# The q, k, v tile is kept for the output projection, whose operands are loaded into it during attention

## The chip, the cores and the metric

One core of a Trainium2 chip runs the whole program in one launch. The metric is device time in microseconds (us), the median of the runs; lower is better. The engines are PE (TensorE, matmuls; PEld its weight loads), ACT (ScalarE), DVE (VectorE), POOL (GpSimd) and SP (SyncE, which here only issues DMAs). Each has its own instruction stream, and they are ordered by semaphores alone.

## What is computed

The input x has the shape 2 x 8 x 256 x 512 (batch B, channel C, feature H, width W). Four residual layers follow one another, each over a group-normalised input:

```
x = x + attention_block(groupnorm(x))     # L0
x = x + experts(groupnorm(x))             # L1: one two-layer MLP per channel
x = x + sphere_conv(groupnorm(x))         # L2
x = x + sphere_conv(groupnorm(x))         # L3
```

The change concerns the end of L0:

```
q, k = rope(split_heads(conv7(Wq x + bq))), ...     # v without rope
o = softmax(q k^T / sqrt(h)) v                      # 8 heads of 32, per batch and channel
y = conv1(einsum('bcgw,cfg->bcfw', o, Wo) + bo)     # Wo per channel; conv1 mixes the 8 channels
```

The projection with Wo has a 256 x 256 matrix for each channel; the 1 x 1 convolution then mixes the channels, and the residual x is added.

## The kernel before

All work is in fp32; products that must be exact enough are split into a high and a low part (fp32r) and take three matmuls.

`program` calls the stages one after the other. Each stage is a block: every engine gets its own list of instructions, and the block ends when all engines have reached its end. A `Scope` gives a stage its tiles and semaphores; when the scope closes, a further small block lets POOL clear its semaphores (`Scope.clear`).

The tile `Q` (128 partitions x 3 x 16 x 520) holds the convolved q, k and v of one batch: `Q[:, 0]` queries, `Q[:, 1]` keys, `Q[:, 2]` values, 16 planes each. A plane is one group g of attention: half of the features (128 rows, 4 heads) of one channel. For each batch, `conv_qkv` fills `Q` and `attention` runs 16 groups over it.

In `attention`:

- SP loads a rotated copy of the group's q and k (`swap`), up to four groups ahead, and stores the finished group (`store`, to the DRAM tensor `attended`). The order written out for SP is: four swaps, then for each g a swap of g + 4 and the store of g. At its end SP waits until all stores have landed (L678).
- POOL rotates a group (`rotate`, five operations, the last at L694, which counts `roped`) and divides the products of a group by the softmax sums (`divide`, L700, in place in `osb`, a tile of two buffers). Its order is divide(g), rotate(g + 4).
- PE forms scores, exponent inputs, sums and products; it turns the values of the next group by transposes (`turn_values`, L743, which counts `filled`).
- ACT takes exponentials and copies: of the products to `osb` (`copy_products`, L828, which waits for the store two groups back), of the sums to `rsb` (L834). DVE reduces maxima and takes the reciprocals of the sums (L880).

In `project_mix`, 16 steps n run over 2 batches x 8 slices of 32 features. For each, PE's `project(n)` is 32 matmuls (L996) with a slice of Wo as stationary operand and the attended values `O` as moving one, into `pm`; ACT adds the bias and writes a high part and a full copy (L1034, four operations); POOL takes the low part (L1050); PE's `mix(n)` is 12 matmuls with the mixing weights `wkp` (L1009); DVE adds bias and residual (L1072) and takes statistics; ACT stores to `x1`. PE's order is project(0), then project(n + 1), mix(n). Before all this SP loads, in this order: the first slice of Wo, four planes pairs of batch 0, the small tensors, the other four, residual rows of n = 0, a slice of Wo, residual rows of n = 1, the rest of Wo, batch 1, and then residual rows as their buffer comes free. DVE builds the mixing weights from the loaded 8 x 8 matrix (L1056, two operations) and splits them (L1062, L1064). `group_stats` follows, then `experts`.

Of the kernel before, what the change touches and what calls it, by code (L numbers as in the profile page):

```python
# [12 lines left out]
P = 128  # L13
# [582 lines left out]
def attention(nc, ctx, b, Q, rope, ad, eye):  # L596
# [39 lines left out]
    rot0, roped_first = g_.sem("rot0"), g_.sem("roped_first")  # L636

# [18 lines left out]
    with nc.Block() as block:  # L656
        @block.sync
        def _(sp):
            def swap(g):
                if g == 2:  # L660
                    sp.wait_ge(roped_first, 1)
                elif g > 2:
                    sp.wait_ge(roped, g - 2)
                for k in range(2):
                    sp.dma_start(ts[k:P:2, g % 2], Q[1 - k:P:2, 0:2, g % FH * C + g // FH, 0:W]).then_inc(swap_in[g % 2], 16)

            def store(g):
                sp.wait_ge(divided, g + 1)
                sp.dma_start(ad[b, g // FH, g % FH * P:(g % FH + 1) * P], osb[:, g % 2]).then_inc(o_out[g % 2], 16)

            for g in range(KEPT):
                swap(g)
            for g in range(NG):
                if g + KEPT < NG:
                    swap(g + KEPT)
                store(g)
            for k in range(2):
                sp.wait_ge(o_out[k], NG // 2 * 16)  # L678

        @block.gpsimd  # L680
        def _(pool):
            def rotate(g):
                src = Q[:, 0:2, g % FH * C + g // FH, 0:W]
                cos, sin = (rope[:, k:k + 1, :].broadcast_to([P, 2, W]) for k in range(2))
                nc.gpsimd.tensor_tensor(tq[:, :], src, cos, ALU.mult).then_inc(rot, 1)
                pool.wait_ge(swap_in[g % 2], (g // 2 + 1) * 32)
                nc.gpsimd.tensor_tensor(ts[:, g % 2], ts[:, g % 2], sin, ALU.mult).then_inc(rot, 1)
                if g >= KEPT:
                    pool.wait_ge(filled, last_keys(g - KEPT))
                pool.wait_ge(rot, 4 * g - 2)  # L690
                nc.gpsimd.tensor_tensor(qk[0][:, g % KEPT], tq[:, :], ts[:, g % 2], ALU.add).then_inc(rot, 1)
                nc.gpsimd.tensor_tensor(tq[:, :], tq[:, :], ts[:, g % 2], ALU.add).then_inc(rot, 1)
                pool.wait_ge(rot, 4 * g)
                nc.gpsimd.tensor_tensor(qk[1][:, g % KEPT], tq[:, :], qk[0][:, g % KEPT].bitcast(F32), ALU.subtract).then_inc(roped, 1)  # L694
                pool.wait_ge(roped, g)

            def divide(g):
                pool.wait_ge(inverted, 2 * g + 2)
                pool.wait_ge(o_copied, g + 1)
                nc.gpsimd.tensor_tensor(osb[:, g % 2], osb[:, g % 2], rsb[:, g % 2], ALU.mult).then_inc(divided, 1)  # L700

            nc.gpsimd.memset(ones_r[:, :].bitcast(F32), 1.0).then_inc(set_up, 1)
            nc.gpsimd.memset(ones[:, :], 1.0).then_inc(set_up, 1)
# [97 lines left out]
        def _(act):  # L801
# [22 lines left out]
            def copy_products(g):  # L824
                act.wait_ge(valued, (g + 1) * WT)
                if g >= 2:
                    act.wait_ge(o_out[g % 2], g // 2 * 16)
# [78 lines left out]
def project_mix(nc, ctx, x, ad, wo, bo, ocw, ocb, x1, tab, t_out):  # L906
# [6 lines left out]
    RQ = P // WT  # L913
    NQ = H // RQ
    CQ = C // 2
    NN = B * NQ
    wt = g.sb("wt", [P, NQ, C, FH, RQ])
    O = g.sb("o", [P, B, C, FH, W])
    bias = g.sb("bias", [P, NQ, 2])
    cb = g.sb("cb", [P, 2])  # L920
    same = g.sb("same", [P, RQ])
    wr = g.sb("wr", [P, 2, C])
    wk = g.sb("wk", [P, 2, 2, RQ, CQ])
# [3 lines left out]
    r = g.sb("r", [P, 2, 2, W])  # L927
    y = g.sb("y", [P, 2, 2, W])
    own = g.sb("own", [P, B * GROUPS])
# [7 lines left out]
    c_in, w_in, o_in = g.sem("c_in"), g.sem("w_in"), [g.sems(f"o_in{b}_", 2) for b in range(B)]  # L937
    r_in, y_out = g.sems("r_in", 2), g.sems("y_out", 2)
    built, avg_set, mix_set = g.sem("built"), g.sem("avg_set"), g.sem("mix_set")
# [3 lines left out]
    def rows(a, n, half):  # L943

        q = n % NQ
        return a[n // NQ, half * CQ:(half + 1) * CQ, q * RQ:(q + 1) * RQ, :].rearrange("c r w -> r c w")

    with nc.Block() as block:
        @block.sync
        def _(sp):  # L950
            def load_weights(q):
                sp.dma_start(wt[:, q].rearrange("p c k f -> p (c k f)"), wo[:, q].rearrange("p c k f -> p (c k f)")).then_inc(w_in, 16)

            def load_residual(n):
                if n >= 2:
                    sp.wait_ge(summed, 2 * (n - 1))
                for half in range(2):
                    sp.dma_start(r[:, n % 2, half], rows(x, n, half)).then_inc(r_in[n % 2], 16)

            def load_values(b, half):  # L960
                for c in range(half * CQ, (half + 1) * CQ):
                    sp.dma_start(O[:, b, c], ad[b, c].rearrange("(h p) w -> p h w", p=P)).then_inc(o_in[b][half], 16)

            load_weights(0)
            load_values(0, 0)
            sp.dma_start(bias[:, :, :].rearrange("p q k -> p (q k)"), bo).then_inc(c_in, 16)
            for k in range(2):
                sp.dma_start(wr[:, k], ocw[k * CQ:(k + 1) * CQ].unsqueeze(1).broadcast_to([CQ, RQ, C])).then_inc(c_in, 16)
                sp.dma_start(cb[:, k:k + 1], ocb[k * CQ:(k + 1) * CQ].unsqueeze(0).broadcast_to([RQ, CQ, 1])).then_inc(c_in, 16)
            sp.dma_start(same[:, :], tab["same_rows"]).then_inc(c_in, 16)  # L970
            sp.dma_start(own[:, :], tab["half_group"]).then_inc(c_in, 16)
            load_values(0, 1)
            load_residual(0)
            for q in range(1, NQ):
                load_weights(q)
                if q == 1:
                    load_residual(1)
            for half in range(2):
                load_values(1, half)
            for n in range(2, NN):  # L980
                load_residual(n)

        @block.tensor
        def _(pe):
            def project(n):
                b, q = n // NQ, n % NQ
                if n < NQ:
                    pe.wait_ge(w_in, 16 if n == 0 else 16 * NQ)
                if n >= 2:
                    pe.wait_ge(m_high, n - 1)  # L990
                for half in range(2):
# [28 lines left out]
        def _(act):  # L1020
            def store(n):
                act.wait_ge(summed, 2 * n + 2)
                for half in range(2):
                    act.dma_start(rows(x1, n, half), y[:, n % 2, half]).then_inc(y_out[n % 2], 16)

            act.wait_ge(c_in, 16 * 7)
# [26 lines left out]
        def _(dve):  # L1053
            dve.wait_ge(c_in, 16 * 7)
            for k in range(2):
                nc.vector.tensor_tensor(wk[:, k].rearrange("p o f c -> p o (f c)").rearrange("p o (f c) -> p o f c", c=CQ),  # L1056
                                        same[:, :].rearrange("p (u f v) -> p u f v", u=1, v=1).broadcast_to([P, 2, RQ, CQ]),
                                        wr[:, k].rearrange("p (o u c) -> p o u c", o=2, u=1).broadcast_to([P, 2, RQ, CQ]), ALU.mult).then_inc(built, 1)
            dve.wait_ge(built, 2)
            flat = [a.rearrange("p k o f -> p (k o f)") for a in (wkp[0][:, :, :, :], wkp[1][:, :, :, :])]  # L1060
            whole = wk[:, :, :, :, :].rearrange("p k o f c -> p (k o f c)")
# [20 lines left out]
            for k in range(2):  # L1082
# [4 lines left out]
                pm[:, 0, 0], B * GROUPS, P, t_out, g.chain, own[:, :])  # L1087
# [263 lines left out]
def sphere_conv(nc, ctx, name, xin, xd, wl, bt, own, xout, t_in, tab, t_out):  # L1351
# [348 lines left out]
    if t_out is not None:  # L1700
# [6 lines left out]
       "L0_conv_Wo", "L0_conv_bo", "L0_conv_o_conv_w", "L0_conv_o_conv_b", "L1_conv_fc1_weight", "L1_conv_fc1_bias",  # L1707
# [3 lines left out]
def program(nc, io, tab, out):  # L1711
# [10 lines left out]
    with ExitStack() as ctx:  # L1722
# [6 lines left out]
        t0 = g.stat_tiles("0")  # L1729
        phase_project(nc, io["x"], [io[f"L0_conv_W{j}"] for j in "qkv"], [io[f"L0_conv_b{j}"] for j in "qkv"], zd, eye, t0)  # L1730
        with ExitStack() as att:
# [68 lines left out]
```

## Time and profile before

| | |
|---|---|
| median of 3 runs | 2518.85 us (2517.76 to 2522.64) |
| profiled execution, its own time | 2523.39 us |
| its span, first to last instruction | 2521.6 us |
| mean granted clock of TensorE | 0.933 of full speed |
| PE busy | 2158.0 us, 86% of the span |
| attention of batch 1 | about 788 to 1133 us |
| `project_mix` with its statistics | about 1134 to 1275 us |

Times in the rows below are microseconds from the span's start, unless marked ns. The granted clock is a share of 2.4 GHz; 0.50 is the level of 1.2 GHz. Durations of PE are modelled at their ends, and matmuls overlap, so a group's busy time is read with the start of the next one beside it. "Idle before" names what released the engine.

### The profile page before, as it was taken

The numbers are of one execution on the slowest core, as the hardware profiler recorded it, in microseconds if no ns is written. First come the engines' busy times: TensorE is split into PE (matmuls) and PEld (weight loads), VectorE is DVE, ScalarE is ACT, GpSimd is POOL, SyncE is SP. The second block draws the span as 40 slices with busy tenths as digits, with TensorE's granted clock in tenths as the row PEclk, the third lists the DMA queues.
The fourth block names the chain that finished last, engine by engine and source line by source line (L and its number), as shares of the span: only waits on it lengthen the run. The fifth ranks groups of instructions, "written<-read, shape, count | busy, mean of one in ns | idle before, by whom it ended". The sixth has DMA issues, their size and how long they took to land. (4 is left out here: it accounts for less than half of the span.)

```text
span 2521.6 us, 37031 instructions
## 1 busy us (share of the span) xinstructions
PE 2158.0 (86%) x13484; PEld 1468.0 (58%) x13484; DVE 1413.8 (56%) x2130; ACT 983.6 (39%) x1819; POOL 1013.5 (40%) x684
## 2 busy tenths in 40 slices
PE   1984869999976999987969989989999958995898
PEld 1874754444375444433448768768778745764676
DVE  3443446777535677742434444444454458995995
ACT  1220004555500455542335435445355324532551
POOL 2220034776203476722313323223233236872893
PEclk9997878999987899998979999999999988998899
DMA  5563940111094011107442432332432329745781
GB/s 184 195 207 113 234 133 22 51 39 39 18 233 129 22 51 39 43 18 261 160 170 90 148 121 100 137 138 84 153 138 100 122 64 234 204 120 144 215 227 61
DMA packets 144745, 312.80 MB, mean 124 GB/s; under 512 B 21691, under 2 KB 35771, under 8 KB 136379
## 3 DMA queue, kind: packets, MB, share of 16 engines
q1 hardware_dynamic: 116442, 267.95, 34.5%
q10 hardware_dynamic: 28160, 43.00, 5.3%
q8 instruction: 84, 1.38, 0.2%
q14 instruction: 59, 0.48, 0.1%
HBM read 226.31 MB, written 71.99 MB: 118 GB/s over the span
## 5 line engine op out<-in xcount | busy, mean ns | idle before, releaser
L866 DVE TENSOR_REDUCE at_nm<-at_ps_a 128x1 f32<-128x512 f32 x512 | 326.3, 679 | 178.2 <-PE at_ps_a L720 178.2
L1279 DVE TENSOR_TENSOR ml_f_low<-ml_f,ml_f_high 128x512 fp32r<-128x512 f32 x128 | 177.1, 1384 | 398.3 <-ACT ml_f_high L1254 398.3
L1328 POOL TENSOR_TENSOR ml_ht_low<-ml_hf,ml_ht_high 128x512 fp32r<-128x512 f32 x128 | 166.1, 1298 | 553.9 <-ACT ml_hf L1251 553.9
L810 ACT ACTIVATE at_pt<-at_ps_c 128x512 f32<-128x512 f32 x512 | 278.0, 595 | 231.3 <-PE at_ps_c L737 231.3
L1250 ACT ACTIVATE ml_ht_high<-ml_ps_h,ml_b1t 128x512 fp32r<-128x512 f32 x128 | 88.3, 690 | 385.9 <-PE ml_ps_h L1189 319.2
L1200 PE MATMUL ml_ps_o<-ml_f_high,ml_ht_high 128*128 128x512 f32 x512 | 202.5, 396 | 38.6 <-DVE ml_f_low L1279 29.2
L561 PE MATMUL cv_ps_pc<-at_taps,cv_z 128*128 128x96 f32 x1248 | 155.0, 284 | 64.6 <-DMA cv_z<-z_scratch 63.4
L1189 PE MATMUL ml_ps_h<-ml_xt_high,ml_f_high 128*128 128x512 f32 x512 | 203.1, 397 | 3.4 <-DVE ml_xt_low L1289 3.4
L1200 PE MATMUL ml_ps_o<-ml_f_high,ml_ht_low 128*128 128x512 f32 x512 | 201.0, 393 | 0.0
L1200 PE MATMUL ml_ps_o<-ml_f_low,ml_ht_high 128*128 128x512 f32 x512 | 200.8, 392 | 0.0
L1189 PE MATMUL ml_ps_h<-ml_xt_high,ml_f_low 128*128 128x512 f32 x512 | 200.2, 391 | 0.0
L1189 PE MATMUL ml_ps_h<-ml_xt_low,ml_f_high 128*128 128x512 f32 x512 | 200.2, 391 | 0.0
L561 PEld LDWEIGHTS cv_ps_pc<-at_taps,cv_z 128*128 128x128 f32 x1248 | 147.9, 198 | 72.5 <-issue 65.5
L720 PEld LDWEIGHTS at_ps_a<-at_qk_high 32*128 32x128 f32 x512 | 51.5, 194 | 226.0 <-DVE at_nm L866 193.2
L720 PE MATMUL at_ps_a<-at_qk_high 32*128 32x512 f32 x512 | 139.9, 535 | 50.0 <-DVE at_qk_low L860 26.9
L700 POOL TENSOR_TENSOR at_osb<-at_osb,at_rsb 128x512 f32<-128x512 f32 x32 | 40.9, 1279 | 267.8 <-DVE at_rsb L880 141.8
L817 ACT COPY at_v<-at_ps_c 128x512 f32<-128x512 f32 x32 | 18.8, 587 | 314.4 <-PE at_ps_c L743 314.4
L580 DVE TENSOR_TENSOR at_q<-cv_ps_pc,at_cb 128x160 f32 (+1 forms) x312 | 77.0, 317 | 109.1 <-PE cv_ps_pc L561 109.1
L760 PE MATMUL at_ps_o<-at_pt,at_v 128*32 128x512 f32 x1024 | 138.1, 611 | 0.0
L768 PE MATMUL at_ps_r<-at_pt,at_ones 128*32 128x512 f32 x1024 | 136.3, 604 | 0.0
L1200 PEld LDWEIGHTS ml_ps_o<-ml_f_high,ml_ht_high 128*128 128x128 f32 x512 | 97.0, 189 | 64.7 <-issue 24.0
L880 DVE RECIPROCAL at_rsb<-at_rsb 128x256 f32<-128x256 f32 x64 | 110.9, 1740 | 41.1 <-ACT at_rsb L834 41.1
(220 smaller groups left out, 5380.4 us busy)
## 6 DMA issues: line engine op xcount, KB each, us to landing
ml_f<-in_L_conv_fc_weight SPq DMA_DIRECT2D x64, 1024.0 KB, 4.9
cv_z<-z_scratch SPq DMA_DIRECT2D x104, 384.0 KB, 7.8
z_scratch<-pj_z SPq DMA_DIRECT2D x64, 384.0 KB, 2.3
at_ts<-at_q SPq DMA_DIRECT2D x64, 256.0 KB, 2.5
sa_xw<-x SPq DMA_DIRECT2D x36, 256.0 KB, 5.1
sb_xw<-x SPq DMA_DIRECT2D x36, 256.0 KB, 4.6
pj_x<-in_x SPq DMA_DIRECT2D x4, 2048.0 KB, 16.1
attended<-at_osb SPq DMA_DIRECT2D x32, 256.0 KB, 2.0
```

The lines of the kernel that those rows point to most:

```text
L561: ins = nc.tensor.matmul(pc[:, s, j, at:at + TW], Zc[:, p, u, j, h * P:(h + 1) * P], T[:, j], start=True, stop=True)
L720: ins = nc.tensor.matmul(ps_a[:, e % RING], qk[a][rows, g % KEPT, 0, t * P:(t + 1) * P], qk[v][rows, g % KEPT, 1], start=(k == 0), stop=(k ...
L760: ins = nc.tensor.matmul(ps_o[h * DH:(h + 1) * DH, :], V[:, g % 2, t, h * DH:(h + 1) * DH], pt[:, t, h], start=(t == 0), stop=(t == WT - 1))
L768: ins = nc.tensor.matmul(ps_r[h * DH:(h + 1) * DH, :], ones[:, :], pt[:, t, h], start=(t == 0), stop=(t == WT - 1))
L810: nc.scalar.activation(pt[:, t, h], ps_c[:, e % RING], ACT.Exp).then_inc(emptied, 1)
L866: nc.vector.tensor_reduce(nm[:, g % 2, t, h:h + 1], ps_a[:, e % RING], AX_X, ALU.max, negate=True).then_inc(maxed, 1)
L880: nc.vector.reciprocal(rsb[:, g % 2, piece], rsb[:, g % 2, piece]).then_inc(inverted, 1)
L1189: ins = nc.tensor.matmul(ps_h[:, s % 2], f1p[a][:, s % 2, k * P:(k + 1) * P], xT[x][:, p, k], start=(k == 0 and (a, x) == TERMS[0]), stop= ...
L1200: ins = nc.tensor.matmul(ps_o[:, q], hT[a][:, s % 2, q * P:(q + 1) * P], f2p[w][:, s % 2], start=(s == 0 and (a, w) == TERMS[0]), stop=(s ...
L1250: nc.scalar.activation(hT[0][:, s % 2], ps_h[:, s % 2], ACT.Relu, bias=b1T[:, bass.ds(e * HT + s, 1)])
L1279: nc.vector.tensor_tensor(f2p[1][:, s % 2], f2[:, s // CH % 2, s % CH], f2p[0][:, s % 2].bitcast(F32), ALU.subtract).then_inc(f2_low, 1)
L1328: nc.gpsimd.tensor_tensor(hT[1][:, s % 2], hf[:, s % 2], hT[0][:, s % 2].bitcast(F32), ALU.subtract).then_inc(h_low, 1)
```

## The change

`attention` gets a list of loads for the projection. For the last batch (`kept_in`) it no longer stores: `divide` writes into the key plane of the group, `Q[:, 1]`. SP, after its last swap, waits for the last rotation and loads the attended values of batch 0 from DRAM into the query planes `Q[:, 0]`, then waits until the values of group 14 have been turned and loads into `Q[:, 2]` what the projection needs: all of Wo in one piece, the mixing weights, biases, and the residual rows of the steps 0 and 1. It waits for all of these at the end of its block. `project_mix` has no loads of its own but residual rows from step 2 on, and reads `Q` in place of `O`. The scope of `Q` stays open until the projection is done. The mixing weights come spread out from the host (`mix_taps`, 128 x 512), so the two DVE operations that built them are gone. `stat_tiles("1")` is taken earlier.

```
-def attention(nc, ctx, b, Q, rope, ad, eye):
+def attention(nc, ctx, b, Q, rope, ad, eye, ahead_of_mix):
...
+    kept_in = b == B - 1
+    planes_in, mix_in = g_.sem("planes_in"), g_.sem("mix_in")
...
-                store(g)
-            for k in range(2):
-                sp.wait_ge(o_out[k], NG // 2 * 16)
+                if not kept_in:
+                    store(g)
+            if kept_in:
+                sp.wait_ge(roped, NG - 1)
+                for c in range(C):
+                    dst = Q[:, 0].rearrange("p (h c) w -> p h c w", h=FH)[:, :, c, 0:W]
+                    sp.dma_start(dst, ad[0, c].rearrange("(h p) w -> p h w", p=P)).then_inc(planes_in, 16)
+                sp.wait_ge(filled, turn["values", NG - 2] + 1)
+                for dst, src in ahead_of_mix:
+                    sp.dma_start(dst, src).then_inc(mix_in, 16)
+                sp.wait_ge(planes_in, 16 * C)
+                sp.wait_ge(mix_in, 16 * len(ahead_of_mix))
+            else:
+                for k in range(2):
+                    sp.wait_ge(o_out[k], NG // 2 * 16)
...
-                nc.gpsimd.tensor_tensor(osb[:, g % 2], osb[:, g % 2], rsb[:, g % 2], ALU.mult).then_inc(divided, 1)
+                dst = plane(1, g) if kept_in else osb[:, g % 2]
+                nc.gpsimd.tensor_tensor(dst, osb[:, g % 2], rsb[:, g % 2], ALU.mult).then_inc(divided, 1)
...
-                if g >= 2:
+                if g >= 2 and kept_in:
+                    act.wait_ge(divided, g - 1)
+                elif g >= 2:
                     act.wait_ge(o_out[g % 2], g // 2 * 16)
...
+class MixTiles:
+    def __init__(self, Q, x, io, tab):
+        flat = Q[:, 2].rearrange("p a w -> p (a w)")
+        at = np.cumsum([0, NQ * C * FH * RQ, 2 * 2 * RQ * CQ, NQ * 2, 2, B * GROUPS, 2 * 2 * W]).tolist()
+        wt, wk, bias, cb, own, r = (flat[:, lo:hi] for lo, hi in zip(at, at[1:]))
...
+        self.loads = [(wt, io["L0_conv_Wo"]), (wk, io["mix_taps"]), (bias, io["L0_conv_bo"]), (cb, io["L0_conv_o_conv_b"]), (own, tab["half_group"])]
+        for n in range(2):
+            for half in range(2):
+                self.loads.append((self.r[:, n, half], mix_rows(x, n, half)))
...
-def project_mix(nc, ctx, x, ad, wo, bo, ocw, ocb, x1, tab, t_out):
+def project_mix(nc, ctx, x, Q, tiles, x1, t_out):
...
-    O = g.sb("o", [P, B, C, FH, W])
...
-            load_weights(0)
-            load_values(0, 0)
...
-            for n in range(2, NN):
-                load_residual(n)
+            for n in range(2, NN):
+                sp.wait_ge(summed, 2 * (n - 1))
                 for half in range(2):
-                    sp.dma_start(r[:, n % 2, half], rows(x, n, half)).then_inc(r_in[n % 2], 16)
...
+                    sp.dma_start(r[:, n % 2, half], mix_rows(x, n, half)).then_inc(r_in[n % 2], 16)
...
-                if n < NQ:
-                    pe.wait_ge(w_in, 16 if n == 0 else 16 * NQ)
...
-                    if q == 0:
-                        pe.wait_ge(o_in[b][half], 16 * CQ)
...
-                            ins = nc.tensor.matmul(pm[c * RQ:(c + 1) * RQ, n % 2, half], wt[:, q, half * CQ + c, k], O[:, b, half * CQ + c, k],
+                            ins = nc.tensor.matmul(pm[c * RQ:(c + 1) * RQ, n % 2, half], wt[:, q, half * CQ + c, k], Q[:, b, k * C + half * CQ + c, 0:W],
...
-            act.wait_ge(c_in, 16 * 7)
...
-            dve.wait_ge(c_in, 16 * 7)
-            for k in range(2):
-                nc.vector.tensor_tensor(wk[:, k].rearrange("p o f c -> p o (f c)").rearrange("p o (f c) -> p o f c", c=CQ),
...
-            dve.wait_ge(built, 2)
...
-                dve.wait_ge(r_in[n % 2], (n // 2 + 1) * 16 * 2)
                 if n >= 2:
+                    dve.wait_ge(r_in[n % 2], n // 2 * 16 * 2)
...
+            tiles = MixTiles(Q, io["x"], io, tab)
...
-                    attention(nc, c2, b, Q, rope, ad, eye)
-        t1 = g.stat_tiles("1")
-        with ExitStack() as c2:
-            project_mix(nc, c2, io["x"], ad, io["L0_conv_Wo"], io["L0_conv_bo"], io["L0_conv_o_conv_w"], io["L0_conv_o_conv_b"], x1, tab, t1)
+                    attention(nc, c2, b, Q, rope, ad, eye, tiles.loads)
+            with ExitStack() as c2:
+                project_mix(nc, c2, io["x"], Q, tiles, x1, t1)
```

## Rows read from the trace of the kernel before

**Rows 1.** Stretches: length, busy time by engine (instructions), granted clock, DMA share, GB/s.

```profile
1126.00:1143.00 17.00, 0.00 (x0) 0.00 (x0) 3.37 (x2) 0.00 (x0) 1.47 (x2) 0.64 0.49 158
...
1164.00:1255.00 91.00, 91.00 (x617) 43.42 (x616) 37.75 (x56) 33.75 (x57) 33.48 (x14) 1.00 0.50 171
```

**Rows 2.** Timeline, end of attention: start, length, engine, line, operation [idle before].

```profile
1124.30 1.04 PE L768 MATMUL at_ps_r<-at_pt,at_ones 128*32 128x512 f32 x8
...
1124.55 0.59 ACT L828 COPY at_osb<-at_ps_o 128x512 f32<-128x512 f32 x1 [1.60 <-PE at_ps_o L760]
...
1129.47 1.26 POOL L700 TENSOR_TENSOR at_osb<-at_osb,at_rsb 128x512 f32<-128x512 f32 x1 [11.86 <-DVE at_rsb L880]
1133.96 0.20 POOL L1045 MEMSET pm_avg<- 128x128 f32 x1 [3.23 <-POOLq L237]
```

**Rows 3.** The page's transfers: the store, KB each, median us from issue to landing.

```profile
attended<-at_osb SPq DMA_DIRECT2D x32, 256.0 KB, 2.0
```

**Rows 4.** SP's release from attention's barrier, and from the two clears (ns; first to last).

```profile
L656 SPq EVENT_SEMAPHORE  x1: 17/17/17, 1133.1 to 1133.1; - x1
```
```profile
L237 SPq EVENT_SEMAPHORE  x2: 17/17/17, 1133.6 to 1133.9; - x2
```

**Rows 5.** Timeline of the projection's start.

```profile
1143.32 3.64 PE L996 MATMUL pm_ps_m<-pm_o,pm_wt 128*32 128x512 f32 x16 [17.98 <-DMA pm_o<-attended]
...
1145.67 0.76 DVE L1056 TENSOR_TENSOR pm_wk<-pm_same,pm_wr 128x256 f32<-128x256 f32 x2 [16.28 <-DMA pm_own<-tab_half_group]
...
1146.92 0.69 DVE L1064 TENSOR_TENSOR pm_wk_low<-pm_wk,pm_wk_high 128x512 fp32r<-128x512 f32 x1
...
1151.22 3.61 PE L996 MATMUL pm_ps_m<-pm_o,pm_wt 128*32 128x512 f32 x16 [4.26 <-DMA pm_o<-attended]
...
1154.97 1.27 ACT L1034 ACTIVATE pm_m_high<-pm_ps_m,pm_bias 128x512 fp32r<-128x512 f32 x2 [28.98 <-PE pm_ps_m L996]
...
1157.47 2.34 POOL L1050 TENSOR_TENSOR pm_m_low<-pm_mf,pm_m_high 128x1024 fp32r<-128x1024 f32 x1 [23.31 <-ACT pm_mf L1034]
```
```profile
1158.66 5.01 PE L996 MATMUL pm_ps_m<-pm_o,pm_wt 128*32 128x512 f32 x32 [3.84 <-DMA pm_wt<-in_L_conv_Wo]
1163.61 0.50 PE L1009 MATMUL pm_ps_z<-pm_m_high,pm_wk_high 128*128 128x512 f32 x1
```

**Rows 6.** Timeline of the steady step.

```profile
1172.77 2.39 POOL L1050 TENSOR_TENSOR pm_m_low<-pm_mf,pm_m_high 128x1024 fp32r<-128x1024 f32 x1 [4.12 <-ACT pm_mf L1034]
1173.07 3.64 PE L996 MATMUL pm_ps_m<-pm_o,pm_wt 128*32 128x512 f32 x32
...
1176.64 0.50 PE L1009 MATMUL pm_ps_z<-pm_m_high,pm_wk_high 128*128 128x512 f32 x1
```

**Rows 7.** Short stretches, columns as in rows 1.

```profile
1130.00:1131.00 1.00, 0.00 (x0) 0.00 (x0) 0.00 (x0) 0.00 (x0) 0.73 (x1) 0.88 0.00 0
1131.00:1132.00 1.00, 0.00 (x0) 0.00 (x0) 0.00 (x0) 0.00 (x0) 0.00 (x0) 0.50 0.43 170
...
1161.00:1162.00 1.00, 1.00 (x12) 0.32 (x8) 0.00 (x0) 0.00 (x0) 0.00 (x0) 0.76 1.04 383
```

**Rows 8.** The last mixing: first and last matmul in the timeline, and a stretch inside.

```profile
1259.85 0.50 PE L1009 MATMUL pm_ps_z<-pm_m_high,pm_wk_high 128*128 128x512 f32 x1 [2.03 <-POOL pm_m_low L1050]
...
1264.06 0.39 PE L1009 MATMUL pm_ps_z<-pm_m_high,pm_wk_low 128*128 128x512 f32 x1
```
```profile
1260.40:1262.00 1.60, 1.60 (x5) 1.26 (x4) 0.19 (x1) 0.00 (x0) 0.00 (x0) 0.52 0.88 328
```

**Rows 9.** Late in attention: POOL's last rotation, a division, PE's turning of values (1060 to 1130).

```profile
1077.28 2.38 POOL L694 TENSOR_TENSOR at_qk_low<-at_tq,at_qk_high 128x1024 fp32r<-128x1024 f32 x1
...
1102.20 1.28 POOL L700 TENSOR_TENSOR at_osb<-at_osb,at_rsb 128x512 f32<-128x512 f32 x1 [16.01 <-DVE at_rsb L880]
```
```profile
L743 PE MATMUL at_ps_c<-top_eye,at_q x12: 272/273/331, 1061.1 to 1098.6; 128*128 128x128 f32 x12
```

**Rows 10.** Transfers, 1120 to 1300 us: the attended values, KB each, median us to landing.

```profile
pm_o<-attended SPq DMA_DIRECT2D x16, 512.0 KB, 7.8
```

More of the change, by code:

```diff
@@ L903, in _, with mix_rows @@
             sp.wait_ge(rope_in, 16 * HEADS // FH)
-def project_mix(nc, ctx, x, ad, wo, bo, ocw, ocb, x1, tab, t_out):
+RQ = P // WT
+NQ = H // RQ
+CQ = C // 2
+class MixTiles:
[3 more added lines that the diff above has]
+        wt, wk, bias, cb, own, r = (flat[:, lo:hi] for lo, hi in zip(at, at[1:]))
+        self.wt = wt.rearrange("p (q c k f) -> p q c k f", q=NQ, c=C, k=FH)
+        self.wk, self.cb, self.own = wk, cb, own
+        self.bias = bias.rearrange("p (q k) -> p q k", k=2)
+        self.r = r.rearrange("p (n k w) -> p n k w", n=2, k=2)
+        self.loads = [(wt, io["L0_conv_Wo"]), (wk, io["mix_taps"]), (bias, io["L0_conv_bo"]), (cb, io["L0_conv_o_conv_b"]), (own, tab["half_group"])]
+        for n in range(2):
+            for half in range(2):
+                self.loads.append((self.r[:, n, half], mix_rows(x, n, half)))
+def mix_rows(a, n, half):
+    q = n % NQ
+    return a[n // NQ, half * CQ:(half + 1) * CQ, q * RQ:(q + 1) * RQ, :].rearrange("c r w -> r c w")
+def project_mix(nc, ctx, x, Q, tiles, x1, t_out):
     g = Scope(nc, ctx, "pm")
-    RQ = P // WT
-    NQ = H // RQ
-    CQ = C // 2
     NN = B * NQ
-    wt = g.sb("wt", [P, NQ, C, FH, RQ])
-    O = g.sb("o", [P, B, C, FH, W])
[L919 to L923, printed above, removed]
+    wt, bias, cb, own, r = tiles.wt, tiles.bias, tiles.cb, tiles.own, tiles.r
     wkp = [g.sb(f"wk_{k}", [P, 2, 2, RQ * CQ], F32R) for k in ("high", "low")]
@@ L926, in project_mix @@
     mp = [g.sb(f"m_{k}", [P, 2, 2, W], F32R) for k in ("high", "low")]
-    r = g.sb("r", [P, 2, 2, W])
     y = g.sb("y", [P, 2, 2, W])
-    own = g.sb("own", [P, B * GROUPS])
     avg = g.sb("avg", [P, P])
@@ L936, in project_mix @@
     TERMS = ((0, 0), (0, 1), (1, 0))
-    c_in, w_in, o_in = g.sem("c_in"), g.sem("w_in"), [g.sems(f"o_in{b}_", 2) for b in range(B)]
     r_in, y_out = g.sems("r_in", 2), g.sems("y_out", 2)
-    built, avg_set, mix_set = g.sem("built"), g.sem("avg_set"), g.sem("mix_set")
+    avg_set, mix_set = g.sem("avg_set"), g.sem("mix_set")
     projected, m_high, m_low, mixed = g.sem("projected"), g.sem("m_high"), g.sem("m_low"), g.sem("mixed")
     summed, stat, aggr = g.sem("summed"), g.sem("stat"), g.sem("aggr")
-    def rows(a, n, half):
-        q = n % NQ
-        return a[n // NQ, half * CQ:(half + 1) * CQ, q * RQ:(q + 1) * RQ, :].rearrange("c r w -> r c w")
     with nc.Block() as block:
@@ L950, in _ @@
         def _(sp):
[L951 to L956, printed above, removed]
-                for half in range(2):
-                    sp.dma_start(r[:, n % 2, half], rows(x, n, half)).then_inc(r_in[n % 2], 16)
-            def load_values(b, half):
-                for c in range(half * CQ, (half + 1) * CQ):
-                    sp.dma_start(O[:, b, c], ad[b, c].rearrange("(h p) w -> p h w", p=P)).then_inc(o_in[b][half], 16)
-            load_weights(0)
-            load_values(0, 0)
-            sp.dma_start(bias[:, :, :].rearrange("p q k -> p (q k)"), bo).then_inc(c_in, 16)
-            for k in range(2):
[L968 to L979, printed above, removed]
-            for n in range(2, NN):
-                load_residual(n)
+            for n in range(2, NN):
+                sp.wait_ge(summed, 2 * (n - 1))
+                for half in range(2):
+                    sp.dma_start(r[:, n % 2, half], mix_rows(x, n, half)).then_inc(r_in[n % 2], 16)
         @block.tensor
@@ L1023, in store @@
                 for half in range(2):
-                    act.dma_start(rows(x1, n, half), y[:, n % 2, half]).then_inc(y_out[n % 2], 16)
-            act.wait_ge(c_in, 16 * 7)
+                    act.dma_start(mix_rows(x1, n, half), y[:, n % 2, half]).then_inc(y_out[n % 2], 16)
             for n in range(NN):
@@ L1053, in _ @@
         def _(dve):
-            dve.wait_ge(c_in, 16 * 7)
-            for k in range(2):
-                nc.vector.tensor_tensor(wk[:, k].rearrange("p o f c -> p o (f c)").rearrange("p o (f c) -> p o f c", c=CQ),
-                                        same[:, :].rearrange("p (u f v) -> p u f v", u=1, v=1).broadcast_to([P, 2, RQ, CQ]),
-                                        wr[:, k].rearrange("p (o u c) -> p o u c", o=2, u=1).broadcast_to([P, 2, RQ, CQ]), ALU.mult).then_inc(built, 1)
-            dve.wait_ge(built, 2)
             flat = [a.rearrange("p k o f -> p (k o f)") for a in (wkp[0][:, :, :, :], wkp[1][:, :, :, :])]
-            whole = wk[:, :, :, :, :].rearrange("p k o f c -> p (k o f c)")
+            whole = tiles.wk
             nc.vector.tensor_copy(flat[0], whole).then_inc(mix_set, 1)
@@ L1086, in project_mix @@
     group_stats(nc, mvg[:, 0].rearrange("p b g -> p (b g)"), mvg[:, 1].rearrange("p b g -> p (b g)"), avg[:, :],
-                pm[:, 0, 0], B * GROUPS, P, t_out, g.chain, own[:, :])
+                pm[:, 0, 0], B * GROUPS, P, t_out, g.chain, own)
 def experts(nc, ctx, x1, fc1, b1, fc2, b2, x2, t_in, eye, t_out):
@@ L1706 @@
        "L0_conv_k_conv_w", "L0_conv_k_conv_b", "L0_conv_Wv", "L0_conv_bv", "L0_conv_v_conv_w", "L0_conv_v_conv_b",
-       "L0_conv_Wo", "L0_conv_bo", "L0_conv_o_conv_w", "L0_conv_o_conv_b", "L1_conv_fc1_weight", "L1_conv_fc1_bias",
+       "L0_conv_Wo", "L0_conv_bo", "mix_taps", "L0_conv_o_conv_b", "L1_conv_fc1_weight", "L1_conv_fc1_bias",
        "L1_conv_fc2_weight", "L1_conv_fc2_bias", "L2_conv_weight", "L2_conv_bias", "L3_conv_weight", "L3_conv_bias"]
@@ L1729, in program @@
         t0 = g.stat_tiles("0")
+        t1 = g.stat_tiles("1")
         phase_project(nc, io["x"], [io[f"L0_conv_W{j}"] for j in "qkv"], [io[f"L0_conv_b{j}"] for j in "qkv"], zd, eye, t0)
@@ L1768 @@
     arrays, io, tab = {}, {}, {}
+    inputs = dict(inputs)
+    w = _np.asarray(inputs.pop("L0_conv_o_conv_w")).reshape(2, C // 2, 2, C // 2)
+    mix_taps = _np.zeros((C // 2, DH, 2, 2, DH, C // 2), _np.float32)
+    for f in range(DH):
+        mix_taps[:, f, :, :, f, :] = w.transpose(3, 2, 0, 1)
+    inputs["mix_taps"] = mix_taps.reshape(P, 4 * P)
     for name in INS:
@@ L1777 @@
         elif name == "L0_conv_Wo":
-            a = a.reshape(C, H // DH, DH, FH, P).transpose(4, 1, 0, 3, 2)
+            a = a.reshape(C, H // DH, DH, FH, P).transpose(4, 1, 0, 3, 2).reshape(P, C * FH * H)
         elif name == "L0_conv_bo":
             a = a.reshape(2, C // 2, H // DH, DH).transpose(1, 3, 2, 0).reshape(P, H // DH * 2)
-        elif name == "L0_conv_o_conv_w":
-            a = a.reshape(C, C).transpose(1, 0)
         elif name == "L0_conv_o_conv_b":
-            a = a.reshape(C, 1)
+            a = _np.tile(a.reshape(2, C // 2).transpose(1, 0), (DH, 1))
         elif name == "L1_conv_fc1_bias":
```

## The prediction, made before the result was known

> **What bounds the kernel now.** I read the page first, then the stretch where the change acts, in order of time, with its waits and transfers, and last the granted clock in short windows. PE is the busiest engine, so time is to be had mainly where PE stands still. The table of stretches shows such a place: PE does nothing from 1126 to 1143 us, while from 1164 to 1255, in the projection, it is busy all the time [rows 1]. What fills the hole is in the timeline. PE's last matmuls of attention start at 1124.30 and take 1.04 us. Behind them come ACT's copies, DVE's reciprocals and POOL's last division, which ends at 1129.47 + 1.26 = 1130.73 [rows 2]. SP then stores that plane; a store takes 2.0 us to land [rows 3], and SP waits for it at its block's end. The barrier is passed at 1133.1, two blocks that clear semaphores follow, released at 1133.6 and 1133.9 [rows 4], and the first instruction of `project_mix` runs at 1133.96 [rows 2].
>
> In the projection PE waits for data three times: until 1143.32 and until 1151.22 for attended values, until 1158.66 for Wo. The first mixing matmul is at 1163.61 [rows 5]. From there PE has a steady step: mixing starts again two steps later at 1176.64, so one step is 6.51 us, and the 32 matmuls of the projection in it take 3.64 with no wait ahead of them [rows 6]. So PE bounds the stage from mix(0) on, and loads bound it before. The gain is what mix(0) moves forward.
>
> **The change part by part.**
>
> *End of attention.* Batch 1 no longer stores, so its block ends with POOL's division. From the store's landing, 1130.73 + 2.0 = 1132.73, to 1133.96 barrier and clears took 1.2 us [rows 2, 3]. The second clear, 1133.6 to 1133.9, about 0.35 with rounding [rows 4], moves behind the projection, because the scope of the q, k, v tile now stays open. The stage starts at 1130.73 + 1.2 - 0.35 = about 1131.6 instead of 1133.96: 2.4 us gained, of which 0.35 is given back ahead of the experts.
>
> *From the stage's start to mix(0).* Before: 1163.61 - 1133.96 = 29.65 us. After, all operands are there, so PE runs project(0) and project(1) one behind the other. With the clock at 1.2 GHz 16 matmuls start within about 3.45 us (the row of 16 has 3.64, its last end included), at 2.4 GHz 32 take 3.64; the row from 1158.66 has both and takes 5.01 for 32 [rows 5, 6]. Which level holds: PE stood still from 1125.3; the granted clock was 0.88 on the mean of 1130 to 1131 and 0.50 in the next microsecond; it rose within 1161 to 1162, in the run of matmuls that began at 1158.66 [rows 2, 5, 7]. PE now resumes at about 1131.6, just behind that fall, so I take a start at the lower level for 16 of the 32: 3.4 + 1.8 = 5.2 us; the ends are 3.6 (all fast) and 6.9 (all slow). Then what mix(0) needs: ACT's four activations and POOL's subtraction. Behind project(0) of before, which ended at 1151.22 + 3.61 = 1154.83, POOL was done at 1159.81, 5.0 us later [rows 5]. Together 10.2, so 29.65 - 10.2 = 19.4 us gained. Project(1) runs inside those 5 us and is hidden by them; mix(0) comes at about 1141.8.
>
> *A new gap.* PE ends project(1) at about 1131.6 + 5.2 + 3.6 = 1140.4 and waits 1.4 us for POOL. At the tail it waits 2.03 us for POOL likewise; the clock then fell while that mix ran, to 0.52, and the mix took 4.6 us (1259.85 to 1264.45) instead of the steady 6.51 - 3.6 = 2.9 [rows 6, 8]. The gap here is shorter: cost 0 to 1.7, I take 0.8.
>
> *Removed on DVE:* building the mixing weights, 0.76 us, done at 1146.4, long ahead of mix(0) at 1163.61: nothing. Of the two conversions that stay the longer takes 0.69 [rows 5]; at the stage's start they are done 8 us ahead of mix(0), and without this cover would cost at most twice that.
>
> *The loads, moved into attention.* On SP: 8 planes of 512 KB; Wo in one piece of 2.1 MB, weights for mixing of 0.26 MB, three small ones, 4 residual pieces of 256 KB; 17 issues, 7.6 MB. The planes wait for POOL's last rotation, which ends at 1077.28 + 2.38 = 1079.7; the rest for the turning of values of group 14, the middle one of three between 1061.1 and 1098.6, so about 1080 [rows 9]. Behind these waits on SP stand only these loads and the block's end; all rotation loads are issued before. At the 383 GB/s of the present stage [rows 7] 7.6 MB take 20 us, so they land near 1100, against a last division ending at 1130.7: 30 us of cover. Cost zero; without the cover each microsecond of lateness is one of the total.
>
> *Edits at nothing:* POOL's division writes into the key plane instead of `osb`, same shape. ACT's copy of products waits for the division two groups back instead of its store: for the last group that division ended at 1103.5, and the copy is at 1124.55 [rows 2, 9]; behind it on ACT stand the sums' copy and exponentials, which it won't hold up. Rotation loads no longer stand behind stores on SP; earlier can't hurt, and gains nothing, since POOL is held up by DVE's reciprocal [rows 2, 9]. PE reads rows of 512 contiguous elements as before.
>
> **Sum:** 2.4 + 19.4 - 0.35 - 0.8 = 20.7 us. The profiled execution took 2523.39 us with a span of 2521.6; it becomes 2502.7. The median of the three runs lies 4.5 us below the profiled one: 2518.85 - 20.7 = 2498.
>
> **The rivals.**
>
> *PE's entry is late.* Today PE has 9.4 us from the stage's start to its first matmul, in which anything that it must do to begin is hidden. For it speaks that no row shows PE starting right behind this barrier. Against it, POOL's first instruction came at 1133.96, at once behind the release of 1133.9 [rows 2, 4]. The price is 2 to 9.4 us: 2500 to 2507. The Trainium skill, "Runtime: NRT & Kernel Launch", section "Instruction fetch mechanics", speaks against the change here: instructions are fetched ahead only in sequence, and a jump beyond the stretch held stalls the engine until the target is fetched. By that rule PE would be late here; POOL's entry above does not show it, and no row here can show it for PE.
>
> *The loads slow attention.* They write for 20 us at 383 GB/s into a tile that PE and POOL use. For a tie the engines would have to stand still for as long as the loads last. Against it: POOL's subtraction took 2.34 us at 1157.47, under today's loads, and 2.39 in the steady stage at 171 GB/s [rows 1, 5, 6]. Time: about 2518.
>
> *Slower: the loads land late,* and SP, which waits for them, holds the block's end. It decides from 1130.7 + 20.7 = 1151.4, which is 71 us after 1080: the loads would have to run below 107 GB/s. The nearest row is the attended values' 7.8 us for 512 KB [rows 10], with several under way; one by one, 15 such units would be 116 us, landing at 1196: 65 us late, 45 of which are not paid for by the gain, 2563. But SP doesn't wait between them.
>
> **How the numbers follow.** What can be told from no change is 0.2%, 5 us. My sum 0.83; PE's late entry 0.10; loads that slow attention 0.04, a tie; late loads 0.03, slower. So faster 0.93, same 0.04, slower 0.03. For the sum alone: project(0) fast and no fall of the clock at mix(0) give 23.1 us, 2495.8; project(0) all slow and the fall give 18.1, 2500.7. The runs before lay from 1.1 below to 3.8 above their median, so downward I go to 2493, and upward to 2506, which takes in most of the late entry.
>
> **What would show it.** In the profile after: no store in batch 1; the 7.6 MB between 1080 and about 1100, landed some 30 us ahead of the last division; the projection's first matmul about 0.9 us behind that division instead of 12.6; one short wait of PE, for POOL, ahead of mix(0), about 10 us after the stage's start; then the step of 6.51 unchanged. Wrong would be: PE idle behind the barrier with nothing late, a longer step in attention while the loads run, or a wait of SP for `planes_in` or `mix_in` after 1130.7.

## The result and the profile after

The changed kernel takes 2506.51 us (2502.84 to 2514.72, 11 runs), the kernel before 2520.34 beside it (2517.21 to 2524.74, 11 runs): ratio 0.9946, interval 0.9936 to 0.9957, so 13.8 us faster. Forecast were 20.7 us and 2498, with a range of 2493 to 2506; the time lies 0.5 us above it. The profiled execution of the changed kernel took 2508.94 us with a span of 2507.2.

First the place of the change. The timeline of the kernel after, from DVE's last reciprocal of attention to the third projection, answers to [rows 2, 5, 6]:

```profile
1135.45 3.36 DVE L897 RECIPROCAL at_rsb<-at_rsb 128x256 f32<-128x256 f32 x2 [9.96 <-ACT at_rsb L851]
1138.89 1.26 POOL L715 TENSOR_TENSOR at_q<-at_osb,at_rsb 128x512 f32<-128x512 f32 x1 [12.03 <-DVE at_rsb L897]
1140.91 0.21 POOL L1042 MEMSET pm_avg<- 128x128 f32 x1 [0.75 <-POOLq L237]
...
1140.94 8.59 PE L994 MATMUL pm_ps_m<-at_q 128*32 128x512 f32 x64 [6.18 <-PEq L237]
...
1146.16 1.27 ACT L1031 ACTIVATE pm_m_high<-pm_ps_m,at_q 128x512 fp32r<-128x512 f32 x2 [10.74 <-PE pm_ps_m L994]
...
1148.67 2.35 POOL L1047 TENSOR_TENSOR pm_m_low<-pm_mf,pm_m_high 128x1024 fp32r<-128x1024 f32 x1 [7.55 <-ACT pm_mf L1031]
...
1151.07 0.50 PE L1007 MATMUL pm_ps_z<-pm_m_high,pm_wk_high 128*128 128x512 f32 x1 [1.54 <-POOL pm_m_low L1047]
...
1154.06 3.64 PE L994 MATMUL pm_ps_m<-at_q 128*32 128x512 f32 x32
```

The last division ends at 1138.89 + 1.26 = 1140.15 and mix(0) starts at 1151.07, 10.9 us later; before it was 1163.61 - 1130.73 = 32.9 [rows 2, 5]. 22.0 us are gone here. PE enters 0.03 us behind POOL's first instruction. Its run of 64 matmuls takes 8.59 us, and its one wait is 1.54 us for POOL's subtraction. The stretches of that time (columns as in rows 1) show a mix(0) at full clock, where the last mixing of before had 0.52 [rows 8]:

```profile
1140.90:1151.00 10.10, 8.59 (x64) 2.37 (x64) 1.14 (x2) 3.83 (x7) 2.54 (x2) 0.84 0.00 0
1151.00:1154.00 3.00, 2.93 (x12) 2.17 (x12) 0.00 (x0) 1.02 (x2) 1.92 (x2) 1.00 0.02 5
```

The last mixing of the kernel after is at full clock too, though PE waits as long ahead of it as before (2.03 us [rows 8]). Its first and last matmul, and a stretch inside:

```profile
1247.57 0.50 PE L1007 MATMUL pm_ps_z<-pm_m_high,pm_wk_high 128*128 128x512 f32 x1 [2.04 <-POOL pm_m_low L1047]
...
1250.19 0.39 PE L1007 MATMUL pm_ps_z<-pm_m_high,pm_wk_low 128*128 128x512 f32 x1
```
```profile
1247.50:1250.00 2.50, 2.44 (x11) 2.02 (x12) 0.79 (x2) 0.00 (x0) 0.01 (x1) 1.00 0.56 210
```

From its start to the end of the stage's block, 1247.57 to 1255.5, are 7.93 us; before, 1259.85 to 1269.4, they were 9.55. The 1.6 us between them were not forecast, and they are luck of the execution: in all 14 profiles of this document PE waits 2.00 to 2.06 us there, and behind that wait the granted clock of the last mixing was 0.54 to 0.68 in seven of them, of kernels with the change and without it, and 1.00 in the other seven.

SP's issues of the loads in the timeline, and below them SP's waits from 1080 on (us in total, times, longest):

```profile
1088.90 3.98 SPq L684 DMA_DIRECT2D at_q<-attended  x8
1092.93 0.56 SPq L687 DMA_DIRECT2D at_q<-in_L_conv_Wo  x1
...
1096.11 6.63 SPq L687 DMA_DIRECT2D at_q<-in_x  x4
```
```profile
SPq L658 <- PEq L658: 28.6, 1, 28.6
SPq L689 <- DMA at_q<-in_x: 8.8, 1, 8.8
```

SP waits 8.8 us for the last landing, and after that 28.6 us for the other engines at the block's end: the loads are done 28 us before anything needs them.

But attention of batch 1 begins 8.8 us later than before. The barriers of the stages show where. Of before, after, and `e12_pad_conv_load` (an experiment below), SP's release from the barrier that ends the taps' stage, the two convolutions and the two attentions (ns; first to last):

```profile
L486 SPq EVENT_SEMAPHORE  x1: 17/17/17, 254.5 to 254.5; - x1
L533 SPq EVENT_SEMAPHORE  x2: 17/17/17, 345.0 to 787.9; - x2
L656 SPq EVENT_SEMAPHORE  x2: 17/17/17, 695.5 to 1133.1; - x2
```
```profile
L486 SPq EVENT_SEMAPHORE  x1: 17/17/17, 257.6 to 257.6; - x1
L533 SPq EVENT_SEMAPHORE  x2: 17/17/17, 352.1 to 796.7; - x2
L658 SPq EVENT_SEMAPHORE  x2: 17/17/17, 702.2 to 1140.4; - x2
```
```profile
L486 SPq EVENT_SEMAPHORE  x1: 17/17/17, 258.9 to 258.9; - x1
L534 SPq EVENT_SEMAPHORE  x2: 17/17/17, 348.3 to 789.1; - x2
L659 SPq EVENT_SEMAPHORE  x2: 17/17/17, 698.7 to 1132.8; - x2
```

A convolution lasts from one release to the next: 345.0 - 254.5 = 90.5 and 787.9 - 695.5 = 92.4 us before, 94.5 and 94.5 after. That is 6.1 us in two stages that the change doesn't name. The same sum over all stages:

| us from barrier to barrier | before | after |
|---|---|---|
| first projection | 181.7 | 185.5 |
| convolutions, both | 182.9 | 189.0 |
| attention, batch 0 | 350.5 | 350.1 |
| attention, batch 1, and output projection | 481.5 | 458.8 |
| experts | 793.6 | 794.5 |
| sphere convolutions, both | 457.7 | 456.2 |

The 22.7 us of the fourth row stand where 20.7 were forecast; 1.6 of them are the tail's. The first projection varies between 176.5 and 188.1 over all profiles below, and kernels whose tiles lie where they lay before have 185.5 (e9) and 186.5 (e11) too, so its 3.8 us are not shown to come from the edit. The sphere convolutions vary by a few us. The two convolutions vary less than the change moves them: see the table after the experiments.

In the convolutions PE waits for the loads of z. The waits in the view of the tile `cv_z` (us, times; PE's matmuls and its weight loads added up, the matmuls alone 63.4, 69.5 and 61.5), with the loads' time to landing, of before, after and `e12_pad_conv_load`:

```profile
  DMA cv_z<-z_scratch: 70.4, 55
DMA to landing us min/median/max: 4.0/7.8/9.8
```
```profile
  DMA cv_z<-z_scratch: 80.2, 63
DMA to landing us min/median/max: 4.0/8.1/10.4
```
```profile
  DMA cv_z<-z_scratch: 67.6, 48
DMA to landing us min/median/max: 4.1/7.2/9.6
```

PE itself reads the tile as fast as before: a weight load from it has a median of 192 ns and a matmul one of 275 ns in all three.

One edit of the change reaches these stages. `stat_tiles("1")`, six small tiles of 960 bytes per partition in all, is now taken ahead of the first projection, since the output projection runs inside the scope of `Q`. All tiles taken after it lie 960 bytes further on: the convolutions' input tile `cv_z` at 124864 in each partition instead of 123904. The old place is a multiple of 512, the new one is 192 past a multiple of 256 (and 64 past one of 128). Below, a tile is on the grid when it begins on a multiple of 256.

### The profile page after: what moved, and what is told of

Same layout as the page of the kernel before. It is cut to its first block and busy times, and to the rows that moved or that the text cites. A ratio compares the mean times of both kernels' runs of the same rounds, so it can differ in the third digit from the quotient of the medians.

```text
span 2507.2 us, 36985 instructions
## 1 busy us (share of the span) xinstructions
PE 2158.5 (86%) x13484; PEld 1471.4 (59%) x13484; DVE 1410.6 (56%) x2128; ACT 983.9 (39%) x1819; POOL 1015.3 (40%) x684
## 5 line engine op out<-in xcount | busy, mean ns | idle before, releaser
L561 PE MATMUL cv_ps_pc<-at_taps,cv_z 128*128 128x96 f32 x1248 | 156.1, 285 | 69.5 <-DMA cv_z<-z_scratch 69.5
L745 PE MATMUL at_ps_c<-at_qk_high 32*128 32x512 f32 x512 | 131.2, 506 | 0.0
```

Of the source, the lines that this page charges most:

```text
L561: ins = nc.tensor.matmul(pc[:, s, j, at:at + TW], Zc[:, p, u, j, h * P:(h + 1) * P], T[:, j], start=True, stop=True)
L745: nc.tensor.matmul(ps_c[:, e % RING], qk[a][rows, g % KEPT, 1, t * P:(t + 1) * P], qk[v][rows, g % KEPT, 0], start=(k == 0), stop=False)
```

## The experiments

Theory A: the moved tiles cost the lost time. Theory B, the rival: the changed inputs in DRAM (the mixing weights as a table, other sizes) move z or the weights there. Theory C: spread between executions. The first four runs shared 23 runs of the kernel before, at 2520.56 us.

**e1_stats_early:** the kernel before, with that one edit.

```
+        t1 = g.stat_tiles("1")      # behind t0
...
-        t1 = g.stat_tiles("1")      # ahead of project_mix
```

> The kernel before with one line moved: the statistics tiles of the projection are taken ahead of the first stage, as in the change, which puts every tile of the first two thirds 960 bytes further on in SBUF, and nothing else. Theory A (where the tiles lie sets the speed of the transfers between SBUF and the z scratch): slower than before by about 7 to 9 us, ratio 1.003 to 1.0035, the first projection +3 to 4 us, each convolution +2 to 4. Theory B (the sizes of the DRAM inputs moved z scratch): ratio 1.000. Theory C (spread between executions): ratio 1.000 and the same stages drift at random.

2528.44 us, ratio 1.0025 (1.0014 to 1.0036); the convolutions take 96.0 and 95.0. The edit alone costs 6 us by the ratio and 8 by the medians, and C falls.

**e2_old_place:** the changed kernel, its tiles where they were. The statistics of layer 0 are dead by the output projection, so its own take their tiles.

```
-        t1 = g.stat_tiles("1")
+        t1 = t0
...
+        g.stat_tiles("1")           # behind project_mix: later tiles keep their place
```

> The changed kernel with the projection's statistics written into the first statistics tiles, whose last reader is long gone, and the old place filled, so that every tile of the first projection, the convolutions and the experts lies where it lay before. Theory A: the whole sum of the prediction, 20 to 22 us below before, ratio 0.9913 to 0.992; the first projection and the convolutions take 181.7, 90.2 and 92.0 us as before. Theory B and C: ratio 0.9946 as the change itself.

2499.06 us, 0.9912 (0.9895 to 0.9929): 21.5 us of gain by the medians, 18 to 26 by the interval. The convolutions take 90.3 and 87.2. A holds.

**e3_pad64:** the changed kernel with 64 bytes more behind the early tiles, so all is moved by 1024 instead of 960.

```
         t1 = g.stat_tiles("1")
+        g.sb("pad", [P, 16])
```

> The changed kernel with 64 bytes of padding behind the early statistics tiles: everything lies 1024 bytes behind its place of before, so the address of the z tiles is again a multiple of 512. Theory A with alignment as its reason: as e2_old_place, ratio about 0.992. Theory A with the place itself as its reason (a bank, the distance to a neighbour): as the change, 0.9946. Theory B and C: 0.9946.

2497.80 us, 0.9907 (0.9890 to 0.9924), with the tiles further away than in the changed kernel. It is the alignment, not the place.

**e4_dram_sizes:** the kernel before with two inputs of the output projection padded in DRAM, of which it reads a corner.

```
-... io["L0_conv_o_conv_w"], io["L0_conv_o_conv_b"], ...
+... io["L0_conv_o_conv_w"][0:C, 0:C], io["L0_conv_o_conv_b"][0:C, 0:1], ...
```

> The kernel before with its two small inputs (mixing matrix and its bias) padded in DRAM to the sizes that they have in the change, the first corner read as before. Theory A: ratio 1.000. Theory B: 1.003, with the first projection and the convolutions slower as in the change. Theory C: 1.000.

2520.42 us, 0.9997 (0.9985 to 1.0010). B falls.

**e12_pad_conv_load** (run last, before 2522.84): the changed kernel with only the convolutions' input tile on the grid again.

```
+    g.sb("pad", [P, 16])
     Zc = g.sb("z", [P, SL, CW_PER, 3, H])
```

> The changed kernel with 64 bytes in each partition left free ahead of the convolutions' input tile, and nowhere else: that tile, which the loads of the scratch tensor write, lies on a multiple of 512 again; all other tiles of the first two thirds stay 448 bytes behind one. Theory A1 (what costs is the loads' writing into rows off the grid): both convolutions fall from 94 to 96 us to 88 to 92 us each, 7 us in all, time 2498 to 2501 us, ratio 0.991 to 0.992. Theory A2 (what costs is the place of the other tiles: the projection's output tile that the store reads, the taps and the q, k, v tile that the convolutions read and write): both convolutions stay at 94 to 96 us, time 2505 to 2508 us, ratio 0.994 to 0.995. If the convolutions fall and the time keeps a part of the loss, that part belongs to the projection's store.

2498.76 us, 0.9909 (0.9893 to 0.9925); convolutions 89.4 and 90.4. These 64 bytes bring the loss back, so theory A1: the loads' destination costs, and the other tiles' places nothing that shows. One of them does leave a trace. DVE's waits for the first projection's stores go with the place of the tile that they read: 47.6 to 50.9 us in 21 or 22 waits where it is off the grid (after, e1, e6, e12), 39.2 to 46.9 in 16 to 18 where it is on it. In e12 they stay long and the time is back all the same, but the interval has 4 us either way, so whether they cost anything stays open.

The next four shared 7 runs of the kernel before, at 2523.88 us. Two ask how fine the grid is; they are e2_old_place with a pad held over the first stages.

**e5_shift256** and **e6_shift128:**

```
+        hold = ExitStack()
+        hold.enter_context(nc.sbuf_tensor("pad", [P, 64], F32))   # 32 in e6
...
+        hold.close()                                              # behind project_mix
```

> As e2_old_place, with 256 bytes of padding ahead of the first projection, released behind the output projection: the tiles of the first stages lie 256 bytes behind their place of before, all later ones where they lay. If a grid of 256 bytes decides the speed of the z transfers: as e2_old_place, ratio 0.991, convolutions near 90 us. If 512: near 0.994, convolutions near 94 to 95.

> The same with 128 bytes of padding. If a grid of 256 or 512 decides: convolutions near 94 to 95 us and z loads near 240 GB/s, ratio 0.994. If one of 128 bytes is enough, and only the 64 of the change hurt: as e2_old_place, 0.991.

2494.08 us, 0.9887 (0.9859 to 0.9916), and 2503.51, 0.9925 (0.9902 to 0.9947). With 256 nothing is lost. 128 is unclear: its time is higher, but the two intervals overlap and its convolutions, 183.8 us together, lie by those of kernels on the grid, as does its loads' landing median, 7.6 us. Whether multiples of 128 are enough stays open.

**e8_all_on_512:** e2_old_place with every tile begun on a multiple of 512.

```
+        over = -(-int(np.prod(s[1:])) * 4 // 32) * 32 % 512
+        if over:
+            self.ctx.enter_context(self.nc.sbuf_tensor(f"{self.name}_{n}_pad", [P, (512 - over) // 4], F32))
```

> As e2_old_place, with every tile of the program padded so that it begins on a multiple of 512 bytes. If only stages that wait for transfers can gain: the load of x at the start and what waits for it 1 to 2 us, the experts and sphere stages nothing as PE bounds them, 2496 to 2499, ratio 0.990 to 0.991. If transfers also hold up the later stages: 2490 or less. If it is the place and not the grid that counts: slower than e2_old_place.

2492.26 us, 0.9872 (0.9852 to 0.9893), between the two times forecast. Its interval lies just below that of e2_old_place, but from e5_shift256, which shares its runs of the kernel before, it can't be told: no other tile is shown to matter.

**e7_loads_exposed:** e2_old_place with the same loads in a block of their own between attention and the projection; attention has none.

```
+def load_ahead(nc, g, Q, ad, ahead_of_mix):
...
+                load_ahead(nc, ga, Q, ad, tiles.loads)
```

> As e2_old_place, but the loads of the change (batch 0, Wo, mixing weights, residual rows) stand in a block of their own between attention and projection, and the block waits for them; batch 1 still stays in the tile. If the gain of the stage is the loads' cover by attention: 20 us of transfers at 383 GB/s and 2 to 3 us of latency and barriers come back, 2521 to 2524, ratio about 1.000 to 1.001. If it came from batch 1 staying on the chip: as e2_old_place, 0.991. If the loads slow attention while they run, the last group's division comes up to 1 us earlier than in e2_old_place.

2495.56 us, 0.9893 (0.9865 to 0.9922). The loads do cost when nothing hides them; in the timeline of this kernel PE starts the projection 24.3 us behind the division's end at 1123.08, instead of 0.8:

```profile
1121.82 1.26 POOL L705 TENSOR_TENSOR at_q<-at_osb,at_rsb 128x512 f32<-128x512 f32 x1 [11.86 <-DVE at_rsb L887]
...
1147.42 8.59 PE L997 MATMUL pm_ps_m<-at_q 128*32 128x512 f32 x64 [29.73 <-PEq L904]
```

Attention of batch 1 and the projection take 343.3 + 138.6 us, against 343.6 + 115.1 in e2_old_place, so the cover is worth 23 us. Yet the time doesn't show it, as the experts' stage, which no edit touches, takes 774.1 instead of 794.5. From here on theory C is that the additional block moves the code of the later stages. Theory D: the loads' new place, or that execution.

**e9_empty_block, e10_all_512_empty, e11_before_empty:** e2_old_place, e8_all_on_512 and the kernel before, each with an empty block ahead of `project_mix` (before: 2526.94, 7 runs).

```
+                with nc.Block():
+                    pass
```

> The kernel of e2_old_place with an empty block between attention and the last projection: a barrier of two to three instructions on every engine and no other work, so that the code of all later stages lies two instructions further on, as it did in e7_loads_exposed; the loads stay in attention. Theory C (the 20 us that the experts stage lost in e7_loads_exposed come from where its code lies): experts 774 us instead of 794, the stage of the projection 115 to 116 us, time about 2479 us, ratio to before about 0.983. Theory D (they come from the loads having been taken out of attention, or from that execution's state): experts 794 us, time 2497 to 2500 us, ratio 0.990 to 0.991.

> The kernel of e8_all_on_512 with the same empty block. Theory C: e8_all_on_512's 2492 us less 20 us, about 2472 us, ratio about 0.980, experts 773 to 775 us, first projection 177 to 178 us. Theory D: 2492 to 2494 us, ratio 0.987 to 0.988, experts 793 us.

> The kernel before with the same empty block ahead of its last projection, nothing of the change. Theory C, with the gain tied to a shift of two instructions whatever the change: experts 774 us instead of 794, time about 2501 us, ratio 0.992. Theory C, with the gain tied to the place itself (the code of before lies one instruction further on ScalarE and four on VectorE than that of e2_old_place): no gain here, 2521 us, ratio 1.000, experts 794 us. Theory D: the same 2521 us; so a fall of 20 us would speak for C, and none would leave it to e9_empty_block.

2483.75 us, 0.9840 (0.9811 to 0.9870); 2478.48, 0.9807 (0.9776 to 0.9838); 2501.49, 0.9904 (0.9879 to 0.9928). Experts 773.7, 773.4 and 773.4 us. An empty block, which does nothing but a barrier, is worth some 20 us in that stage, with the change and without it, so D falls. C is what is left. The experts' stage of before and of e11_before_empty, from barrier to barrier (columns as in rows 1):

```profile
1269.40:2063.00 793.60, 726.23 (x3204) 594.86 (x3204) 352.52 (x384) 356.15 (x642) 220.74 (x161) 0.96 0.34 119
```
```profile
1272.50:2045.90 773.40, 722.94 (x3204) 592.51 (x3204) 352.56 (x384) 356.13 (x642) 220.84 (x161) 0.98 0.35 122
```

The instructions are as many, and the waits are less. The waits put down to issue there (pauses for which the profile shows nothing that was waited for), first ACT, then PE's loading (total, times, longest), and the packets of one queue of instructions from 1245 to 2040 (count, MB), before and e11_before_empty:

```profile
ACT ml_ht_high L1250 <- issue: 66.7, 6, 17.0
PEld ml_ps_o L1200 <- issue: 24.0, 3, 11.4
```
```profile
ACT ml_ht_high L1250 <- issue: 50.0, 6, 8.7
PEld ml_ps_o L1200 <- issue: 7.0, 3, 2.9
```
```profile
q14 instruction: 17, 0.14, 0.1%
```
```profile
q14 instruction: 7, 0.06, 0.0%
```

Ten packets of instructions fewer, and 17 us less of unexplained pause on either engine. In the compiled programs the experts' loop of ScalarE, 323 instructions, starts at its instruction 1216 (before), 1215 (e2_old_place), 1217 (e9_empty_block) and 1218 (e11_before_empty), the slow ones first; the starts on PE, VectorE and SyncE don't order the kernels so, that on GpSimd does.
Over all profiles, both convolutions together:

| | us |
|---|---|
| `cv_z` 192 past a multiple of 256: after, e1_stats_early | 189.0, 191.0 |
| on a multiple of 256: before, e2, e3, e4, e5, e7 to e12 | 177.5 to 183.5 |
| 128 past one: e6_shift128 | 183.8 |

## Why the prediction missed

- **The failed step** is the early `stat_tiles("1")`. I read the diff for what each instruction does and costed no edit outside the last two stages; neither the sum nor the edits at nothing have an entry for this one. It issues no instruction. It moves `cv_z` to 192 past a multiple of 256, the loads of z become slower, and PE, which waits for them in both convolutions, ends the two 6 to 8 us later than before. e1, e2, e3 and e12 show it from four sides; with it mended the changed kernel stands at 2497.8 to 2499.1 (e2, e3, e12), where 2498 was forecast. That the two agree so closely is in part luck: the kernel before had 2520.6 to 2522.8 beside these runs and not the 2518.85 from which I counted, so the gain is 21.5 to 24.1 us where I had 20.7.
- **End of attention:** forecast from the division's end to the stage's start 0.85 us, measured 1140.91 - 1140.15 = 0.76; against before's 3.23 [rows 2] 2.5 gained, forecast 2.4. It held.
- **Stage's start to mix(0):** forecast 10.2 us, measured 10.16. The start at 1.2 GHz is there too: 64 matmuls take 8.59 instead of the 7.3 of two steady rows [rows 6], at a granted clock of 0.84 in that stretch. Over the ten kernels with the change they take 8.58 to 10.00; my bound for a slow clock was 6.9 + 3.6 = 10.5.
- **The fall of the clock at mix(0),** 0.8 us, was not paid: 1154.06 - 1151.07 = 2.99 us, the steady length, at 1.00, and so it was in all ten kernels with the change, behind a wait of 1.53 or 1.54 us. I took the tail of before [rows 8] for what a wait of 2.03 us does; behind the same wait the clock fell in only half of the profiles, so that row could not carry the cost. The sum without it is 21.5 us, which is inside the interval of e2_old_place.
- **Loads hidden:** held, with 28 us of cover where I had 30. Attention's last division comes 343.4 us behind the convolution's end instead of 342.8; in e7_loads_exposed, without the loads, it comes 343.1 us behind. These differences lie within what the profiles differ by, and whether the loads cause them stays open.
- **PE's late entry** falls: 0.03 us behind POOL. The rule of the Trainium skill named there does not show at this block's start.
- **Loads that slow attention to a tie, loads that land late:** neither happened.

## What to carry to other kernels

An allocation is an edit too: when a tile's place in the program changes, compare the addresses of all tiles that DMAs write, and keep those on a multiple of 256 bytes, where nothing was lost here, above all where an engine waits for their loads. If a stage that was not touched changes its length, look at addresses and at the place of the code before looking for traffic. A gain that is counted out at the place of the change should be checked there, by barriers, and the rest of the program by itself.

## What the runs showed of the hardware

- A load into rows of 3072 bytes that begin 192 past a multiple of 256 in SBUF takes longer: a landing median of 8.1 us (after) and 8.0 (e1_stats_early) instead of 6.9 to 7.8 in the eleven kernels on the grid. It made the stages that wait for it 3 to 4% longer than before. The Trainium skill, "DMA: Bandwidth & Descriptors", section "How a descriptor splits into AXI transactions", has a descriptor that doesn't start on a multiple of 256 bytes begin with a transaction from the boundary below; its 576 bytes from 224 take four transactions instead of three. Carried over from the reads of which it speaks to these writes, a row would take 13 instead of 12, an estimate of 8%. At 192 past the trace agrees in direction, with 3 to 17% by the landing medians. At 128 past, where the rule gives 13 as well, e6_shift128 has 7.6 us and convolutions of 183.8 us and does not show it, so the rule alone does not explain the runs.
- An empty block ahead of a long loop made that loop's stage 20 us shorter, in three kernels of three. e10_all_512_empty, which joins it with the change and the alignment, is the fastest at 2478.48 us, not distinguishable from e9_empty_block.
- How long PE had waited did not settle its granted clock: behind 2.00 to 2.06 us at the projection's tail the last mixing had 1.00 in seven profiles and 0.54 to 0.68 in seven.
